# A graph and attention block on one core: the products of xn computed per pair of column chunks with seven half-size products, and a new form of the reciprocals

## What was changed

The 32 chunks become 16 units. A unit is a pair of chunks of one weight, of groups g and g + 4. Units 0 and 1 are computed as before, in half-size products (half of the columns of xn, half of the output columns). Each unit from 2 on is computed with seven half-size products (P1 to P7) in place of eight, by Winograd's form of Strassen's scheme: the sums of halves of xnT are made once (Xf, XS, with GpSimd, ScalarE and VectorE), the sums of halves of the weights once a unit by GpSimd (`tw_sums`), and sums of products are made by copying a PSUM tile to another one, in which the next product goes on adding. Matmuls have 313 and 312 columns in place of 512, 512 and 226. The quotient 1 / (Q * Ksum + 1e-06) is made as exp(-ln(...)) on ScalarE and one Newton step on VectorE, in place of the reciprocal. The indirect DMAs are issued by GpSimd between its weight sums, at most seven a unit; two of the eight pieces of `cells` move behind the first stage, and PART_TILE is moved by three tiles.

```diff
-XSCALE = 1024.0
+XSCALE = 512.0
...
+    CELLS_AT = {1: 0, 4: 1, 5: 2, 9: 3, 12: 4, 13: 5}
+    CELLS_LATE = {1: 6, 3: 7}
...
+        XS = [sb(f"XS{j}", [P, HK, 2, HN], F16, o) for j, o in enumerate(
+            (RD, RD + 10048, RC + 30720, RG))]
+        Xf = [sb(f"Xf{j}", [P, HK, HN], F32, RB + 10016 * j) for j in range(3)]
+        Qs = sb("Qs", [P, 2, N], F32, RE)
+        Kb = sb("Kb", [P, 2, N], F32, RE + 16384)
...
+        B11, B21, T_1, T_2, T_3, T_4, B22 = 0, 1, 4, 5, 6, 7, 8
+        XS_WAIT = {"P5": 1, "P6": 3, "P7": 3, "P3": 4}
+        PRODUCT = {"P1": (BX, "A11", B11), "P2": (BX, "A12", B21), "P3": (BW, "S4", B22), "P4": (BZ, "A22", T_4),
+                   "P5": (BW, "S1", T_1), "P6": (BY, "S2", T_2), "P7": (BZ, "S3", T_3)}
+
+
+        ORDER = [(0, "C11"), (0, "C12"), (0, "C21"), (0, "C22"), (1, "C11"), (1, "C22"), (1, "C21"), (1, "C12")]
+        for u in range(PLAIN, NU):
+            ORDER.append((u, "P1"))
+            if u > PLAIN:
+                ORDER += [(u - 1, "P3"), (u - 1, "P4")]
+            ORDER += [(u, "P5"), (u, "P6"), (u, "P2"), (u, "P7")]
+        ORDER += [(NU - 1, "P3"), (NU - 1, "P4")]
+
...
-        PART_TILE = {i: s for s, i in enumerate((21, 22, 24, 25, 27, 28, 30, 31, 33, 34))}
+        PART_TILE = {i: s for s, i in enumerate((24, 25, 27, 28, 30, 31, 32, 33, 34, 35))}
...
+            pool.wait_ge(xt_free, 5)
+            pool.wait_ge(xs_ok, 3)
+            pool.tensor_tensor(Xf[0][:, :, :], *both(0, 0, 0), ALU.add).then_inc(xf_ok, 1)
...
+            pool.wait_ge(xt_free, NT)
+            pool.tensor_tensor(Xf[1][:, :, :], *both(0, 0, HN), ALU.add)
+            pool.tensor_tensor(Xf[2][:, :, :], *both(0, HK, HN), ALU.add).then_inc(xf_ok, 1)
+            pool.wait_ge(xf_ok, 2)
+            pool.tensor_tensor(Xf[2][:, :, :], Xf[1][:, :, :], Xf[2][:, :, :], ALU.add).then_inc(xf_ok, 1)
+            pool.wait_ge(xf_ok, 3)
+            pool.tensor_tensor(Xf[1][:, :, :], Xf[0][:, :, :], Xf[1][:, :, :], ALU.subtract).then_inc(xf_ok, 1)
+            pool.wait_ge(xf_ok, 4)
+            pool.tensor_tensor(Xf[0][:, :, :], Xf[2][:, :, :], Xf[0][:, :, :], ALU.subtract).then_inc(xf_ok, 1)
+            pool.wait_ge(xs_lo, 2)
+            pool.tensor_tensor(Xf[1][:, :, :], *both(0, HK, 0), ALU.add).then_inc(xf_ok, 1)
+            pool.wait_ge(xf_ok, 6)
+            pool.tensor_tensor(Xf[1][:, :, :], Xf[1][:, :, :], Xf[0][:, :, :], ALU.subtract).then_inc(xf_ok, 1)
...
+            def tw_sums(u):
+
+                s0 = at["chunk", u, 0] % NR
+                w = raw[:, s0:s0 + 2, :].rearrange("p a (q n) -> p a q n", q=2)
+                for i in range(2):
+                    landed(pool, at["chunk", u, i])
+                if u > PLAIN:
+                    pool.wait_ge(w_lo, split_at(u - 1, "u"))
+                pool.tensor_tensor(Tw[:, 0:3:2, :], w[:, 1, :, :], w[:, :, 0, :], ALU.subtract).then_inc(pool_tw, 1)
+                pool.wait_ge(pool_tw, 2 * nth(u) - 1)
+                pool.tensor_tensor(Tw[:, 1, :], w[:, 1, 1, :], Tw[:, 0, :], ALU.subtract).then_inc(pool_tw, 1)
+                pool.wait_ge(pool_tw, 2 * nth(u))
+                pool.tensor_tensor(Tw[:, 3, :], w[:, 0, 1, :], Tw[:, 1, :], ALU.subtract).then_inc(tw_ok, 1)
...
+            def scattered_ahead(u):
+
+                compared = sum(v + (kind(v) == "Q") < u for v in CELLS_AT)
+                return min(SCAT * (u - PLAIN), CPP * compared)
+
+            tw_sums(PLAIN)
+            for u in range(PLAIN + 1, NU):
+                for c in range(scattered_ahead(u - 1), scattered_ahead(u)):
+                    scatter(c)
+                tw_sums(u)
+            for c in range(scattered_ahead(NU - 1), ET):
+                scatter(c)
...
+            def pass_x(u):
+                act.wait_ge(xn_done, done(u, "P1"))
+                act.wait_ge(y_free, u)
+                if u + 1 < NU:
+                    act.wait_ge(sum_read, u + 2)
+                else:
+                    act.wait_ge(so_ok, WO_ + 1)
+                act.activation(half_of(BY), half_of(BX), ACT.Copy).then_inc(y_set, 1)
...
+            def inverse(p, i):
+                act.wait_ge(feat_ok, 6 * p + 4 + i)
+                steps(act.activation(T1[1][:, :], Qs[:, i, :], ACT.Ln, bias=small[:, :], scale=ksum[:, i:i + 1]))
+                act.activation(T1[1][:, :], T1[1][:, :], ACT.Exp, scale=-1.0).then_inc(feat_exp, 1)
...
+            for u in range(PLAIN, NU):
+                last = u - 1 if u > PLAIN else None
+                if kind(u) == "S":
+                    inverse(u // 4, 0)
+                if u + 1 < NU:
+                    square_unit(u + 1)
+                pass_x(u)
+                if last and kind(last) != "V":
+                    b_out(last)
+                u_hi(u)
+                b22_hi(u)
+                if last and kind(last) != "V":
+                    z_out(last)
+                if u + 1 < NU:
+                    a_hi(u + 1)
+                if kind(u) in "KV":
+                    feature(u - 1, 0)
+                if kind(u) == "S":
+                    v_high(u // 4, 0)
+                if kind(u) == "Q":
+                    v_high(u // 4 - 1, 1)
+                if kind(u) != "V":
+                    p5_out(u)
+                if kind(u) in "KV":
+                    feature(u - 1, 1)
+                if kind(u) == "S":
+                    inverse(u // 4, 1)
+                pass_y(u)
+                if kind(u) != "V":
+                    y_out(u)
+                    x_out(u)
+                if u + 1 < NU:
+                    t_hi(u + 1)
+                if 3 <= u < 3 + KC:
+                    norm_wo(u - 3)
+
+            v_high(HK - 1, 1)
+            for j in range(4):
+                job(("half", WO_, 0, j))
+            b_out(NU - 1)
+            z_out(NU - 1)
+            for j in range(4):
+                job(("half", WO_, 1, j))
...
+            def product(u, name):
+
+                b, x_op, q = PRODUCT[name]
+                if q in (B11, B21):
+                    q += 2 * (u % 2)
+                if name == "P1":
+                    pe.wait_ge(w_lo, split_at(u, "a"))
+                    pe.wait_ge(x_free, u)
+                elif name == "P5":
+                    pe.wait_ge(w_lo, split_at(u, "t"))
+                    pe.wait_ge(w_free, u)
+                elif name == "P6":
+                    pe.wait_ge(y_set, nth(u))
+                elif name == "P7":
+                    pe.wait_ge(w_lo, split_at(u, "u"))
+                    pe.wait_ge(z_set, nth(u))
+                elif name == "P3":
+                    pe.wait_ge(w_lo, split_at(u, "c"))
+                    pe.wait_ge(w_read, nth(u))
+                elif name == "P4":
+                    pe.wait_ge(z_read, nth(u))
+                if u == PLAIN and name in XS_WAIT:
+                    pe.wait_ge(xs_lo, XS_WAIT[name])
+                first = name in ("P1", "P5")
+                for k in range(HK):
                     for wp, ap in ((0, 0), (0, 1), (1, 0)):
-                        for a, b in NCOLS:
-                            mm = pe.matmul(acc_of(c)[:, a:b], whl[:, i, wp, k, :], xnT[:, k, ap, a:b],
-                                           start=(k == 0 and wp == 0 and ap == 0), stop=(k == KC - 1 and wp == 1))
+                        for a, c in NPIECE:
+                            start = first and k == 0 and wp == 0 and ap == 0
+                            mm = pe.matmul(half_of(b)[:, a:c], whl[:, q, wp, k, :], moving(x_op, k, ap, a, c),
+                                           start=start, stop=(k == HK - 1 and wp == 1), skip_group_check=not first)
                 mm.then_inc(xn_done, 1)
 
             def degrees(a, b):
...
+                product(u, "P1")
+                if u > PLAIN:
+                    product(u - 1, "P3")
+                if u + 1 < NU:
+                    sums(u + 1)
+                else:
+                    sums_wo()
+                if u > PLAIN:
+                    product(u - 1, "P4")
+                for name in ("P5", "P6", "P2", "P7"):
+                    product(u, name)
+            product(NU - 1, "P3")
...
+            def z_in(u):
+
+                dve.wait_ge(xn_done, done(u, "P7"))
+                dve.wait_ge(w_read, nth(u))
+                to = to_of(u)[:, 1, halves_at(1)]
+                dve.tensor_tensor(to, half_of(BZ), to, ALU.add).then_inc(z_read, 1)
...
+            def inverse(p, i):
+
+                n = 6 * p + 5 + i
+                steps(dve.tensor_scalar(T1[0][:, :], Qs[:, i, :], ksum[:, i:i + 1], 1e-6, ALU.mult, ALU.add))
+                dve.wait_ge(feat_exp, n)
+                steps(dve.tensor_tensor(T1[0][:, :], T1[0][:, :], T1[1][:, :], ALU.mult))
+                steps(dve.scalar_tensor_tensor(T1[1][:, :], T1[0][:, :], 2.0, T1[1][:, :], ALU.subtract, ALU.mult))
+                dve.tensor_tensor(Qs[:, i, :], Qs[:, i, :], T1[1][:, :], ALU.mult).then_inc(feat_ok, 1)
+                dve.wait_ge(feat_ok, n)
...
```

(167 more changed lines are left out.)

599 lines of the change are left out of this document (369 added, 230 removed).

## The program it belongs to

```python
xn = _layernorm(x, axis=-1)                      # x: 1250 x 1024
# graph part: agg = segment_sum(h[src], dst); out = h @ W_self + (agg * deg_inv) @ W_neigh + b, twice
# mix part, all weights 1024 x 1024:
query, keyp, value = xn @ Wq + bq, xn @ Wk + bk, xn @ Wv + bv
fmap = lambda t: elu(t) + 1.0
Q, K = fmap(query), fmap(keyp)
KV, Ksum = sum(K * value, axis=1), sum(K, axis=1)
Z = 1.0 / (Q * Ksum + 1e-06)
mix = gelu((Q * KV * Z) @ Wo + bo)
x = x + graph(xn, W_self0, W_neigh0, W_self1, W_neigh1) + mix
x = x + ffn(_layernorm(x))
```

## Where the time went without the edit

| | us |
|---|---|
| measured, median of 3 runs (1187.44 to 1187.9) | 1187.53 |
| span of the profiled execution | 1185.2 |
| PE busy | 1149.3 (97%) |
| PE weight loads busy | 619.6 (52%) |
| DVE busy | 682.1 (58%) |
| ACT busy | 356.0 (30%) |
| POOL busy | 390.6 (33%) |

### Profiler output for the unedited kernel

The page is one execution under the profiler, slowest core; times in us unless marked ns, Lnnn a source line. Parts: engine busy times, 40 slices in busy tenths (PEclk is TensorE's granted clock), DMA queues, the critical chain, the costliest instruction groups (busy, mean ns, idle before and its releaser), DMA issues.

```text
span 1185.2 us, 15184 instructions
## 1 busy us (share of the span) xinstructions
PE 1149.3 (97%) x6273; PEld 619.6 (52%) x6273; DVE 682.1 (58%) x1241; ACT 356.0 (30%) x446; POOL 390.6 (33%) x224
## 2 busy tenths in 40 slices
PE   4899999999999999999999999999999999989978
PEld 3555555555555554444444555444444445479934
DVE  7866846658485773343437634746563345582663
ACT  5635234243324223322311122313110012252540
POOL 1266776767778774676500000000000000000000
PEclk8999999999999999999999999999999999999989
DMA  9846436253451439633821135323220080000005
GB/s 264 334 95 155 97 59 155 20 137 55 102 112 8 106 73 288 161 55 97 289 62 40 62 118 184 106 75 107 89 85 23 18 160 1 1 1 1 1 15 159
DMA packets 156151, 117.61 MB, mean 99 GB/s; under 512 B 93401, under 2 KB 132569, under 8 KB 155058
## 3 DMA queue, kind: packets, MB, share of 16 engines
q1 hardware_dynamic: 86744, 103.41, 28.0%
q0 software_dynamic: 69024, 13.07, 8.5%
q10 hardware_dynamic: 314, 0.16, 0.0%
HBM read 90.13 MB, written 21.41 MB: 94 GB/s over the span
## 4 chain that ended last, share of the span: by engine, by line
PE 93%; DVE 3%; issue 1%; ACT 1%; DMA 1%; SPq 0%; POOL 0%; POOLq 0%; ACTq 0%
PE ps L1059 35%; PE ps L991 32%; PE ps L1088 7%; PE ps L1122 7%; PE ps L1162 7%; PE ps L1192 3%; PE ps L978 2%; DMA x_all<-in_x_dram 1%; PE ps L1109 1%; DVE stats L1208 1%; PE ps L955 0%; DVE xnT L1262 0%; SPq L441 0%; ACT xs L657 0%; DVE whl L1256 0%
## 5 line engine op out<-in xcount | busy, mean ns | idle before, releaser
L602 POOL DMA_INDIRECT at_scratch<-copies,cell x160 | 343.0, 2144 | 161.7 <-DMA at_scratch<-copies,cell 90.7
L991 PE MATMUL ps<-xnT,whl 128*128 128x512 f16 (+1 forms) x2160 | 381.8, 339 | 0.0
L991 PEld LDWEIGHTS ps<-xnT,whl 128*128 128x128 f16 x2160 | 210.6, 98 | 168.9
L1059 PE MATMUL ps<-hb,hT 128*128 128x512 f16 x960 | 207.7, 379 | 1.3 <-DVE hT L1540 1.3
L1059 PEld LDWEIGHTS ps<-hb,hT 128*128 128x128 f16 x960 | 93.9, 98 | 114.5 <-DVE hT L1540 1.8
L1059 PE MATMUL ps<-hb,VT 128*128 128x512 f16 x480 | 103.9, 379 | 1.5 <-ACT S_b L744 1.5
L1059 PE MATMUL ps<-hb,xnT 128*128 128x512 f16 x480 | 104.2, 379 | 0.0
L583 POOL PARTITION_ALL_REDUCE ag_fw<-am_fw x9 | 3.2, 354 | 303.3 <-DVE am_fw L1422 303.3
L1088 PE MATMUL ps<-AT,P 125*128 125x512 f16 (+1 forms) x480 | 84.9, 339 | 0.0
L1122 PE MATMUL ps<-P,AT 125*128 125x512 f16 x360 | 79.0, 379 | 0.0
L1059 PEld LDWEIGHTS ps<-hb,VT 128*128 128x128 f16 x480 | 46.9, 98 | 58.0 <-ACT S_b L744 1.9
(11 more groups left out here) (233 smaller groups left out, 1211.7 us busy)
## 6 DMA issues: line engine op xcount, KB each, us to landing
raw<-in_L_gnn_W_neigh_dram SPq DMA_DIRECT2D x32, 512.0 KB, 4.5
raw<-in_L_gnn_W_self_dram SPq DMA_DIRECT2D x24, 512.0 KB, 5.2
key_b<-key_scratch SPq DMA_DIRECT2D x8, 1250.0 KB, 6.9
raw<-in_L_mix_Wo_dram SPq DMA_DIRECT2D x16, 512.0 KB, 3.6
parts<-at_scratch POOLq DMA_DIRECT2D x20, 312.5 KB, 4.6
at_scratch<-zeros POOLq DMA_DIRECT2D x6, 1020.0 KB, 17.8
x_all<-in_x_dram SPq DMA_DIRECT2D x9, 512.0 KB
x_acc<-in_x_dram SPq DMA_DIRECT2D x9, 512.0 KB
```

What stands on the lines that cost most here:

```text
L602: pool.indirect_dma_start(out=at_scr[c % 2][:, :], out_offset=bass.IndirectOffsetOnAxis(ap=cell[:, c:c + 1], axis=0), in_=copies[:, c:c + ...
L991: mm = pe.matmul(acc_of(c)[:, a:b], whl[:, i, wp, k, :], xnT[:, k, ap, a:b], start=(k == 0 and wp == 0 and ap == 0), stop=(k == KC - 1 and ...
L1059: mm = pe.matmul(half_bank(i), stationary[:, k, ap, t * TP:t * TP + P], hb[:, n % 2, k, wp, :], start=(k == 0 and wp == 0 and ap == 0), st ...
```

## On the chip

Change in run time: +9.5%.

The changed kernel takes 1300.36 us (median; 1296.5 to 1303.92) where the kernel before takes 1187.49: 1.0949 times as long, 95% interval 1.0926 to 1.0972. It is 113 us slower. The forecast was 1168.5 us.

What follows compares the result with a forecast made beforehand. TensorE was taken to bound the first stage, with GpSimd tightest beside it. 41 us saved, less 8 for loop waits, 8 before the first P5 and 6 for late counts, left 19: 1168.5 us, range 1148 to 1190.

Steps and rivals of the forecast that it cites:

- The price of the products: First stage, TensorE: seven half products about 22.5 us against 25.5 for a pair of chunks; fourteen units save 41 us.
- I take off 8 us for waits in the loop: Units from 2 on: GpSimd's weight sums and seven indirect DMAs need 23 us against 22.5, costing 8 us of waits.
- the first P5 should wait about 8 us: Before the loop: GpSimd's eight sums, 47 us in all, precede its first weight sum, so P5 waits about 8 us.
- some 6 us of wait: Behind the first stage: 69 remaining DMAs need about 190 us; TensorE reaches tile 31 after 161 us and waits some 6.
- The case for a slower kernel: GpSimd and chained PSUM copies hold a unit at 25 us, late counts stop TensorE 25 us: about 1197 us; slower 0.17.

## Looking back

### Why the prediction was wrong

The main cause of the 113 us is GpSimd. The seven-product scheme gives it sums of halves of xn and of weights beside the 160 indirect DMAs that it had already, and these come late, keep VectorE from working, and leave DMAs over for the next stage. With its sums thin (16 columns in place of 512 or 625, the rest left out), four DMAs a unit and only 90 of them, and one PSUM copy moved ahead on ScalarE, the kernel took 1182.65 us in place of 1300.36, with all seven-product units in place; that move was worth 6.7 us where it was measured alone, on a kernel with GpSimd relieved in its loop. So about 110 of the 118 us belong to GpSimd's sums and DMAs, if that move is worth as much there.

Even so the scheme hardly pays. In that last kernel the fourteen units took 350 us against 358 before, where 41 us were there to be saved: TensorE still waited 25 us, 13 of them at one place, for VectorE at the end of the stage. The kernel as a whole was 5 us faster than the one before, with 70 DMAs left out that the kernel before has too. What the kernel before would gain without them was not run; in its units TensorE stands idle for only 1.5 us, and in the half products 0 to 3 not at all.

**The price of the products was right.** It was put at 22.5 us a unit (a pair of chunks of 128 columns) against 25.5; the trace has 7 x 3.23 = 22.6. The Trainium skill, page "TensorE: Matmul & The Clock Gate", section "Wait — 56ns, not 53.3ns?", adds about 2.5 ns to a matmul's columns at 2.4 GHz; by that, 24 matmuls are an estimated 3.19 us, and the trace with 3.23 agrees closely. Forty-one us were there to be saved on TensorE.

**The step "I take off 8 us for waits in the loop" failed, and it is the largest miss.** Waits in the fourteen units were 82 us, and some 30 us more went because products ran at 1.2 GHz after a wait; together 112 us against 41 saved. The sum had seen GpSimd at 23 us a unit against 22.5 and priced that as an overrun of a few us. Measured in the stage, its three weight sums take 3.0 + 1.8 + 1.9 = 6.7 us (4.8 were forecast from an add that took 2.4), and seven DMAs of 2.25 us with about 0.46 of issue 19: about 26 us a unit, more than the 22.6 of the products. In five of the units it also stood in front of its first sum, 25 us in all, until VectorE had read the sums of the unit before. GpSimd in the changed kernel, 100 to 500 us:

```profile
L725 POOL DMA_INDIRECT at_scratch<-copies,cell x97 | 218.6, 2254 | 67.6 <-issue 45.8 <-DMA at_scratch<-copies,cell 17.2 <-DVE cell L1652 4.2
...
L712 POOL TENSOR_TENSOR Tw<-raw 128x1024 f32<-128x1024 f32 x14 | 42.2, 3014 | 25.3 <-DVE whl L1603 25.3
...
L716 POOL TENSOR_TENSOR Tw<-raw,Tw 128x512 f32<-128x512 f32 x14 | 26.1, 1865 | 1.1
L714 POOL TENSOR_TENSOR Tw<-raw,Tw 128x512 f32<-128x512 f32 x14 | 25.2, 1799 | 1.1
```

The engines hand each unit on in a fixed order, so a late sum stops TensorE by way of another engine: before the longest wait in the units (10.3 us, for a square of ScalarE) ScalarE had itself stood for 14.6 us until a weight sum was there. With four DMAs a unit in place of seven, the units went from 432 to 395 us; with the weight sums cut to 16 columns, to 394; with both, to 371. VectorE and ScalarE did not come near full, as the forecast had it: with GpSimd's sums and DMAs cut down they were busy for 246 and 235 of 350 us.

**The clock was missing from the sum.** In the units of the kernel before, the granted clock is 1.00; in those of the changed kernel it is 0.89 in the mean, with single half products of 24 matmuls at 6.3 us in place of 3.2 behind waits of 6.9 and 10.3 us. A wait was priced at its own length; here each us of it cost 1.4 ((82 + 30) / 82).

**The step "the first P5 should wait about 8 us" held, but the start had a larger loss that was not in the sum.** P5, the first product of the units that needs sums, waited 5.5 us, and the eight sums of xn took 45 us where 47 were forecast. But 14 us were lost before that, in unit 1, which needs no sums at all. GpSimd's sums of xn kept VectorE out: three operations of VectorE on three elements a partition took 4.4 to 5.1 us each. First VectorE, then GpSimd, in the changed kernel:

```profile
52.59 4.36 DVE L1584 TENSOR_SCALAR sct<-sct 128x3 int32<-128x3 int32 x1
56.99 4.84 DVE L1586 TENSOR_SCALAR sct<-sct 128x3 int32<-128x3 int32 x1
61.86 0.17 DVE L1587 TENSOR_SCALAR sc<-sct 128x3 f32<-128x3 f32 x1
62.06 0.18 DVE L1588 RECIPROCAL sct<-sc 128x3 f32<-128x3 f32 x1
62.27 5.08 DVE L1589 TENSOR_SCALAR inv<-sct 128x3 f32<-128x3 f32 x1
```

```profile
52.01 4.91 POOL L691 TENSOR_TENSOR Xf<-xnT 128x2500 f32<-128x2500 f16 x1 [16.23 <-DVE xnT L1631]
56.90 4.90 POOL L692 TENSOR_TENSOR Xf<-xnT 128x2500 f32<-128x2500 f16 x1
61.88 5.46 POOL L694 TENSOR_TENSOR Xf<-Xf,Xf 128x2500 f32<-128x2500 f32 x1
```

Each of the three long operations of VectorE ends within 0.1 us of an add of GpSimd (56.92, 61.80 and 67.34 us). They make the scale of unit 1. The two low parts of its weights that VectorE made next took 11.85 us together, where each takes 1.28 with the sums of xn thin, and TensorE waited 12.1 us. The Trainium skill, page "SBUF — State Buffer", section "Who interferes with whom", says that a VectorE instruction in a mode that uses two ports contends with GpSimd for a shared pair, that whoever issues first has the pair for the whole instruction and that the other "fully blocks". Here the trace agrees: the three operations began behind the adds and ended with them, while the one that began at 61.86 us, just ahead of the third add, took 0.17, and a reciprocal inside that add 0.18. With the sums of xn thin the wait was 1.7 us, unit 2 began 18 us earlier and the kernel took 1273.35 us, 27 less than the changed one.

**The step "some 6 us of wait" for the late counts was too small, and that it fits the DMAs taken by themselves is luck.** The place was right: TensorE stopped before tile 31, 161 us behind the stage. But it stopped for 19.6 us, waited 2.2 us once more and lost some 5 us at the lower clock, and the stretch grew by 27 us. The forecast gave the last 69 DMAs 190 us from 30 us before the end of the stage. By the rate of the kernel before (31 DMAs in 98 us) they need 219; they took 210, but from 49 us before that end, so that the two errors cancelled. With the last 40 DMAs left out, that stretch took 212 us in place of 236 and the kernel 1272.3 us. TensorE stopped at 695 us, the last DMA was issued at 693, and the counts were there at 701.6, which by itself is a wait of some 7 us. Then VectorE's first add of them took 12.4 us, beside six adds of GpSimd that ran back to back:

```profile
697.30 2.29 POOL L755 DMA_DIRECT2D parts<-at_scratch  x4 [2.30 <-DMA at_scratch<-copies,cell]
699.61 13.81 POOL L765 TENSOR_TENSOR x_acc<-x_acc,b_b 125x1024 f32<-125x1024 f32 x6
```

```profile
701.65 12.44 DVE L1660 TENSOR_TENSOR AT<-parts 128x1250 f16<-128x1250 f16 x1 [36.41 <-DMA parts<-at_scratch]
```

In the kernel before the same instruction took 0.8 us: GpSimd's first six adds were done by 555.7 us and the first count was added at 562.9. That GpSimd's adds would now fall on the counts was not in the sum. VectorE's add, issued while one add of GpSimd ran, stayed blocked through those behind it as well. So here the block did not end with one instruction, as the Trainium skill's rule quoted above would have it, and the measurement decides.

**The case for a slower kernel named the right engine and the right late counts,** a unit at 25 us and 25 us behind the stage, 1197 us in all. The 25 us behind the stage were right (27). The sum was not: 6 us saved in the units, 8 lost at the start and 25 behind the stage make about 1214. And the unit came to 30.9 us (432 / 14), as waits and the clock come on top of GpSimd's own 26.

**The new form of the quotient is a side matter.** With VectorE's reciprocal back and the seven products in place, the kernel took 1292.0 us, 8 us less. ScalarE's two table loads, Ln and Exp (5.2 us) stood in front of the copy that P7 needs; the reciprocal put its 8.0 us in front of other waits.

What stays open: with the sums thin, both their time on GpSimd and the shut-out of VectorE go, so within the units the two are not parted in full. Four DMAs a unit in place of seven gave 37 us while VectorE's operations were still stretched (2.75 us in place of 1.29 for the low parts of raw weights), so lateness alone is enough for a loss of this size; both changes together gave 61, so the sums cost something beside it, as time or as shut-out. Nor was it tried whether the whole of the sums on another engine would let the seven products pay.

### What to carry to other kernels

When TensorE is full, a scheme that takes an eighth of its work away pays only if every engine that feeds it fits into the shorter period with room to spare: add up each one's time per period from rows of its own, with what it waits for in it, and count an overrun as a stop of TensorE and a fall of its clock, not as its own few us. Elementwise work on GpSimd can also stop VectorE: look for operations of VectorE that take far too long for their size and end with one of GpSimd's. And when an engine is given work ahead of a list of DMAs, ask first where the end of that list will fall and what waits for it.

### What the runs showed of the hardware

- Operations of VectorE on 128x3 elements (TENSOR_SCALAR, in SBUF) took 4.4 to 5.1 us while GpSimd ran adds of 2500 elements, and 1.5 to 2.1 us against memsets of 2436 elements. With neither they took about 0.2, and so did a reciprocal of 128x3 in the middle of such an add.
- Adds of GpSimd that follow one another without a gap can keep an add of VectorE out as a whole: six of them took 13.8 us, and VectorE's add, begun 2 us after the first of them, ended behind the last (12.4 us for 0.8).
- GpSimd's sums of 1024 elements took 3.0 us in the mean in the units (2.7 to 3.6), beside a busy VectorE, and its adds of 1024 elements behind the stage 2.3 to 2.4; sums of 512 elements took 1.26 to 2.4 us.
- The engine named in a wait need not be the slow one: with four DMAs a unit in place of seven, TensorE's waits for ScalarE's squares went from 19.5 us to 4.0, though nothing of ScalarE's work had changed; its own waits for GpSimd's sums fell from 38.7 to 3.7.
